# Attention's low products as 64x64 quadrants in every step, key sums alone in groups of eight

### Which function is being tuned?

```python
qkv = jnp.einsum('bnc,dc->bnd', x, qkv_w) + qkv_b
qkv = qkv.reshape(B, N, 3, HEADS, HEAD_DIM).transpose(2, 0, 3, 1, 4)
q, k, v = (qkv[0], qkv[1], qkv[2])
attn = jnp.einsum('bhqd,bhkd->bhqk', q, k) * scale
attn = jax.nn.softmax(attn, axis=-1)
out = jnp.einsum('bhqk,bhkd->bhqd', attn, v)
```

### What was edited?

`pv_lo` now runs in every step, behind `pv_hi`, for one step of keys: four matmuls of 64x64, one per quadrant of the array. The upper 64 partitions of `plo` go to accumulator `a` and the lower 64 to `b`; the first half of the keys goes to output partitions 0 to 63 and the second to 64 to 127. The key sums stay in groups of eight, in a function of their own. The last low product of a block now signals that its accumulators are complete (`s_A`, before the last `pv_hi`), and ScalarE's copy of `a` stands one exponential later.

```diff
--- before.py
+++ after.py
@@ -526,32 +526,32 @@
                 for j in range(2):
                     for half, dst in enumerate((a, b)):
                         rows = slice(64 * half, 64 * half + 64)
-                        op = tensor.matmul(dst, vh[h % 2][rows, kp + 16 * j],
-                                           pup[i % PRING][rows, j * 512:(j + 1) * 512, 1],
-                                           start=(kp == 0 and j == 0),
-                                           stop=(kp == NKP - 1 and j == 1),
-                                           tile_position=(64 * half, 0))
+                        tensor.matmul(dst, vh[h % 2][rows, kp + 16 * j],
+                                      pup[i % PRING][rows, j * 512:(j + 1) * 512, 1],
+                                      start=(kp == 0 and j == 0), stop=False,
+                                      skip_group_check=True, tile_position=(64 * half, 0))
+
+            def pv_lo(i):
+                h, kp, n = head_of(i), kp_of(i), i // NKP
+                tensor.wait_ge(s_plo, i + 1)
+                for j in range(2):
+                    for half, k in enumerate((2 * n % 3, (2 * n + 1) % 3)):
+                        rows = slice(64 * half, 64 * half + 64)
+                        op = tensor.matmul(acc[k][64 * j:64 * j + 64, :], vh[h % 2][rows, kp + 16 * j, 0:64],
+                                           plo[i % PRING][rows, j * 512:(j + 1) * 512],
+                                           start=False, stop=(kp == NKP - 1),
+                                           skip_group_check=True, tile_position=(64 * half, 64 * j))
                 if kp == NKP - 1:
                     op.then_inc(s_A, 1)
 
-            def pv_lo(gr):
+            def sums(gr):
                 i0 = gr * G
-                h, n = head_of(i0), i0 // NKP
-                b = acc[(2 * n + 1) % 3]
-                tensor.wait_ge(s_plo, i0 + G)
+                n = i0 // NKP
                 if kp_of(i0) == 0:
                     if n == 0:
                         tensor.wait_ge(s_lo, last_tile_on(6) + 1)
                     else:
                         tensor.wait_ge(s_cs, n)
-                for i in range(i0, i0 + G):
-                    kp = kp_of(i)
-                    for q in range(0, 128, 32):
-                        j, e = divmod(q, 64)
-                        tensor.matmul(b[q:q + 32, :], vh[h % 2][:, kp + 16 * j, e:e + 32],
-                                      plo[i % PRING][:, j * 512:(j + 1) * 512],
-                                      start=False, stop=False, skip_group_check=True,
-                                      tile_position=(0, q))
                 for i in range(i0, i0 + G):
                     kp = kp_of(i)
                     for j in range(2):
@@ -627,14 +627,19 @@
                     scores(i)
                 if i == NS:
                     block(0, 1, 0, 4)
-                low_due = i >= LB and (i - LB) % G == G - 1
-                low_first = low_due and (i - LA) % NKP == 0
-                if low_first:
-                    pv_lo((i - LB) // G)
+                sums_due = i >= LB and (i - LB) % G == G - 1
+                sums_first = sums_due and (i - LA) % NKP == 0
+                if sums_first:
+                    pv_lo(i - LB - 1)
+                    pv_lo(i - LB)
+                    sums((i - LB) // G)
                 if LA <= i < NS + LA:
                     pv_hi(i - LA)
-                if low_due and not low_first:
-                    pv_lo((i - LB) // G)
+                if i > LB and (i - LB) % G != 0 and not sums_first:
+                    pv_lo(i - LB - 1)
+                if sums_due and not sums_first:
+                    pv_lo(i - LB)
+                    sums((i - LB) // G)
             for q in range(NQD + 1):
                 for k, P, a, b in products(q):
                     if (k, P) != (0, 1):
@@ -814,7 +819,7 @@
                                   bias=bv_sb[:, p:p + 1]).then_inc(s_ah, 1)
 
             for i in range(NS):
-                if i % NKP == 3 and i >= NKP:
+                if i % NKP == 4 and i >= NKP:
                     evac_a(i // NKP - 1)
                 if i >= 2:
                     exps(i)
```

### Where does the old version spend its time?

How to read it: one execution, slowest core, us unless ns; L and a number is a source line. 1 busy time by engine, 2 the same in 40 slices (tenths; PEclk the granted TensorE clock), 3 DMA queues, 4 the chain that set the end, 5 groups by cost and what they waited for, 6 DMA issues and landing times.

```text
span 3253.9 us, 66956 instructions; the slowest of 8 cores (3247.1 to 3253.9 us)
## 1 busy us (share of the span) xinstructions
PE 3204.4 (98%) x25736; PEld 1435.5 (44%) x25736; DVE 2198.5 (68%) x2397; ACT 1626.7 (50%) x1744; POOL 166.9 (5%) x141
## 2 busy tenths in 40 slices
PE   6999999999999999999999999999999999999999
PEld 2444444444444444444444444444444444444444
DVE  6555556666578778888788887887887536544463
ACT  3222223323377777777777777777776403121220
POOL 1222212211000000000000000000000000000000
PEclk9999999999999999999999999999999999999999
DMA  7485476976621220212102122021210643683342
GB/s 224 120 222 170 136 222 180 235 207 195 176 97 41 55 53 3 67 41 55 53 3 67 41 54 54 2 68 41 54 54 2 200 125 115 185 236 116 101 140 94
DMA packets 222117, 350.11 MB, mean 108 GB/s; under 512 B 27864, under 2 KB 140504, under 8 KB 215920
## 3 DMA queue, kind: packets, MB, share of 16 engines
q1 hardware_dynamic: 217072, 329.03, 36.0%
q0 software_dynamic: 4736, 16.80, 1.7%
HBM read 234.98 MB, written 110.78 MB: 106 GB/s over the span
## 4 chain that ended last, share of the span: by engine, by line
PE 94%; DVE 2%; DMA 2%; issue 1%; ACT 0%; DVEq 0%; SPq 0%; ACTq 0%
PE ps_s L508 21%; PE ps_a L529 10%; PE ps_c L561 7%; PE ps_s L612 5%; PE ps_s L616 5%; PE ps_s L614 5%; PE ps_a L551 5%; PE ps_x L529 5%; PE ps_s L481 2%; PE ps_s L483 2%; PE ps_s L482 2%; PE ps_x L551 2%; PE ps_s L477 2%; PE ps_s L479 2%; PE ps_s L478 2%; PE ps_a L481 1%
## 5 line engine op out<-in xcount | busy, mean ns | idle before, releaser
L1216 DVE SCALAR_TENSOR_TENSOR plo<-p 128x1024 bf16<-128x1024 f32 x1024 | 1190.7, 1218 | 316.8 <-ACT p L744 315.6
L744 ACT ACTIVATE p<-ps_s,nsh 128x1024 f32<-128x1024 f32 x1024 | 1133.4, 1115 | 418.4 <-PE ps_s L508 406.6
L529 PE MATMUL ps_a<-p,vh 64*128 64x512 bf16 x2752 | 629.9, 384 | 2.0 <-issue 1.7
L529 PE MATMUL ps_x<-p,vh 64*128 64x512 bf16 x1344 | 410.4, 384 | 1.0 <-issue 1.0
L508 PE MATMUL ps_s<-qh,kh 64*128 64x512 bf16 x2048 | 399.1, 377 | 1.1
L508 PE MATMUL ps_s<-qh,kl 64*128 64x512 bf16 x2048 | 400.1, 375 | 0.0
L508 PE MATMUL ps_s<-ql,kh 64*128 64x512 bf16 x2048 | 399.2, 374 | 0.0
L612 PE MATMUL ps_s<-op,wr 128*128 128x512 bf16 x800 | 303.2, 379 | 3.8 <-DVE qb L1283 2.8
L616 PE MATMUL ps_s<-op,wr 128*128 128x512 bf16 x800 | 303.2, 379 | 0.0
L614 PE MATMUL ps_s<-op,wr 128*128 128x512 bf16 x800 | 303.2, 379 | 0.0
L529 PEld LDWEIGHTS ps_a<-p,vh 64*128 64x128 bf16 x2752 | 196.5, 94 | 160.3 <-issue 22.4
(11 more groups left out here) (249 smaller groups left out, 4341.8 us busy)
## 6 DMA issues: line engine op xcount, KB each, us to landing
wr<-WS_s SPq DMA_DIRECT2D x280, 256.0 KB, 2.7
WS_s<-wos SPq DMA_DIRECT2D x20, 1024.0 KB, 6.4
xn<-xN SPq DMA_DIRECT2D x32, 512.0 KB, 9.2
xt<-xT SPq DMA_DIRECT2D x16, 1024.0 KB, 14.9
V_s<-vt SPq DMA_DIRECT2D x16, 1024.0 KB, 5.0
vh<-V_s SPq DMA_DIRECT2D x16, 1024.0 KB, 12.0
WS_s<-woa SPq DMA_DIRECT2D x20, 768.0 KB, 5.0
op<-XO_s SPq DMA_DIRECT2D x14, 1024.0 KB, 8.5
```

The lines of the kernel that those rows point to most:

```text
L529: op = tensor.matmul(dst, vh[h % 2][rows, kp + 16 * j], pup[i % PRING][rows, j * 512:(j + 1) * 512, 1], start=(kp == 0 and j == 0), stop=( ...
L744: scalar.activation(out=p32[i % PRING][:], in_=ps_s[i % 2][:], func=AF.Exp, scale=0.125, bias=nsh[:, h // 2:h // 2 + 1]).then_inc(s_p32, 1)
L1216: vector.scalar_tensor_tensor(out=plo[i % PRING][:], in0=p32[i % PRING][:], scalar=PSCALE, in1=pup[i % PRING][:, :, 1], op0=ALU.mult, op1= ...
```

### How fast was the old version?

| What | Value |
|---|---|
| time, median of 3 runs | 3257.0 us (3255.19 to 3257.45) |
| the profiled execution's own time | 3255.5 us |
| its span, slowest core (core 7) | 3253.9 us |
| spans of the eight cores | 3247.1 to 3253.9 us |
| granted TensorE clock, mean of a core | 0.998 to 1.000 |
| TensorE matmul busy | 3204.4 us (98%) |
| VectorE busy | 2198.5 us (68%) |
| ScalarE busy | 1626.7 us (50%) |
| the exponential (line 744), 1024 times | 1133.4 us, 1115 ns each |
| making `plo` (line 1216), 1024 times | 1190.7 us, 1218 ns each |

### Faster or slower?

The kernel now needs 5.2% more time.

| | before | after |
|---|---|---|
| time, median of 4 runs each | 3257.2 us | 3427.3 us (3426.4 to 3430.0) |
| ratio to before, 95% interval | | 1.0524 (1.0506 to 1.0542) |
| span of the slowest core | 3253.9 us | 3424.9 us |
| matmul busy | 98% | 98% |

What follows compares the result with a forecast made beforehand. TensorE alone was to set the pace: fifteen more form changes cost 1.5 us per group, less 0.3 us gained, so 1.2 us, 150 us over 128 groups, giving 3405 us; a little off made 3395 us, range 3215 to 3470.

Steps and rivals of the forecast that it cites:

- What bounds the stage: Attention: ScalarE limits the eight exponential steps before; after, with six sets per step, TensorE alone sets the pace.
- The gain: Attention: low products move into ScalarE's time, steps of 1.30 us; 0.3 us less per group, 37 us in all.
- The cost of a change of form: TensorE in the attention: each change between matmul forms costs about 0.1 us, read from the 128x32 edges before.
- a little taken off: Attention total: lowered from 3405 to 3395 us, since changes between two forms of the same 64 rows may drain less.
- The number of changes: Attention, per group of eight steps: two changes of form before, 17 after, so fifteen more.
- The later copy of the accumulator: Start of a new block: the awaited copy starts later, but the 1.97 us sums about cover it; at most 20 us.
- The other side: Attention: only 64-to-128-row changes drain the array, so 37 us come through, 3220 us; chance of faster 0.30.

### Why the kernel became slower, and where the prediction was right

**The main cause.** TensorE loses about 0.11 us each time the form of its matmuls (the rows and columns of the array that one of them uses) changes, and moving the low products into every step raised the number of such changes from two to 15 per group of eight steps. With the low product of a step made two 64x128 matmuls like its neighbours (one set, as long as the quadrants' set; it leaves out half of the keys' low products), everything else left in place, the kernel took 3238.7 us instead of 3427.3: 188.6 us / (13 x 128) = 0.113 us per change. With the very same matmuls as in the changed kernel, but the quadrants of two steps put together, there are nine changes per group, and the kernel took 3341.2 us: 86.1 us / (6 x 128) = 0.112 us per change. With the quadrants of eight steps put together (three changes) it took 3269.0 us, and the sets of quadrants followed each other every 0.21 to 0.22 us, so it isn't the quadrants themselves that cost.

**What bounds the stage** was right: ScalarE in the steps before, TensorE alone once each step has its low product. Before, eight exponentials ran back to back in 8.92 us and TensorE followed them; after, each in a step with a low product waited 0.43 us for its scores.

**The gain** was forecast as 37 us: six sets of 0.216 us make a step of 1.30 us, and the low products run in time that ScalarE needs anyway. The mechanism is there, the size was half. In the kernel whose low products are 64x128, without the added changes of form, the total was 18 us below the kernel before (3238.7 against 3256.8). The term mis-sized is the set: those around the products with the values begin 0.22 to 0.23 us apart, so that a step took 1.314 us and not 6 x 0.216 = 1.296. Over 1024 steps the 0.018 us are 18 us, nearly all of what is missing.

**The cost of a change of form** was read as 0.10 us from the two edges of the 128x32 group in the old trace, and then carried over to an edge between 64x128 and 64x64, with a little taken off because both have 64 rows. It was slightly more, 0.112 to 0.113 us, and nothing is to be taken off. With the low products in the old 128x32 form in each step the kernel took 3407.6 us with 14 changes per group, 0.110 us per change, close to the 3427.3 us of quadrants with 15. The Trainium skill, TensorEngine Tiling (Array Packing), section Key Properties, says that a change of the tiling mode drains TensorE. Its section Available Configurations lists 64x128 and 64x64 as different configurations. The traces agree that such a change costs time, about 0.11 us in either pair of forms; that it is the draining that costs it they don't show.

**The number of changes** was forecast as 17 per group, with a low product in each of eight steps. That step of the prediction was a miscount: the schedule has none in the first step and two in the last, so there are 15. It was luck that the errors in the number and in the cost nearly cancel: 13 x 0.113 = 1.47 us more per group, where 15 x 0.10 = 1.5 us was forecast. With the 0.112 us found from the pairs and 18 us of gain instead of 37 the sum is 13 x 0.112 x 128 - 18 = 168 us, and 170 us was measured. Forecast were 138 us (3395 us): too little, by the gain put at twice its size and by what was taken off. The range, 3215 to 3470 us, was wide enough to hold a gain as well as this loss.

**The later copy of the accumulator** was put at 20 us at most, because the key sums should cover it. They do: TensorE waited for it 3.6 us in the whole run.

**The other side**, that 64x64 slips in freely behind 64x128 and the kernel takes 3220 us, fell with its condition. What it would have brought can be read from the kernel without added changes: 3239 us, and not 3220.

**What stays open** is what the 0.11 us consist of. In the trace after, the weight loads behind a change of form begin together with their matmuls, where loads within a form begin one set (0.22 us) ahead; such a load is listed with 0.10 to 0.11 us. An array that must empty and a load that can't be hidden would look much the same here, and no run parts them. One comparison leans towards the load: with 128x32 products in each step their loads are listed with 93 ns, those of the quadrants in the changed kernel with 103, and a step took 1.531 us against 1.541 (means over some 1500 steps in the middle of each trace). The two forms differ in more than that, so it is a hint and no proof.

### What carries over to other kernels?

Count the changes of matmul form in a loop, not only its matmuls: here each cost 0.11 us, half a set of 512 columns, and it made hardly a difference whether the rows of the form changed too (0.110 us) or its columns alone (0.112 us). Keep products of one form together, or give a small product the form of its neighbours; spreading it over the steps to fill another engine's time pays only if it brings no new change of form. The busy share of TensorE hides such a loss (98% before and after): the distances between starts show it, and so does the wait of the engine that follows.

### What did the runs show of the hardware?

Four 64x64 quadrants over 512 columns took 0.21 to 0.22 us per set where sets of them followed each other, about as much as two 64x128 matmuls (0.21 to 0.23) or four 128x32 (1.74 us for eight sets). A low product that adds to the accumulators that the 64x128 matmuls just ahead of it write costs nothing extra for that: in the 64x128 form it began 0.23 us after them. A load of 64x64 weights was listed with 103 ns and one of 64x128, with twice the columns, with 94 ns. The Trainium skill, TensorEngine Tiling (Array Packing), section Gotcha 2: Feature Incompatibilities, says that column tiling excludes the fast weight load. These two numbers fit it, but no run shows that it is the reason. Within a form the load was hidden in either case: in the kernel with quadrants in groups of eight each set's loads but the first began one set ahead, so the longer load cost nothing there.
